# Loads and tables issued in the block of a normalisation, and experts' results fetched in six groups

**Trace summary.** One profiled execution on the slowest core, in us unless ns is written; L12 is line 12 of the kernel. 1 busy time (PEld: TensorE's weight loads), 2 busy tenths in 40 slices (PEclk: granted clock), 3 DMA queues, 4 the chain that ended last, 5 costly groups with the idle time before them and its releaser, 6 DMA issues. The chain is left out here.

```text
span 2644.7 us, 39140 instructions
## 1 busy us (share of the span) xinstructions
PE 1937.1 (73%) x12493; PEld 1393.8 (53%) x12493; DVE 1143.6 (43%) x3226; ACT 815.8 (31%) x2452; POOL 744.5 (28%) x1401
## 2 busy tenths in 40 slices
PE   4985799967998589998627650004799966997796
PEld 3324799954444435554527620004699963444696
DVE  3465111124564487775561259825211123564111
ACT  2531111101565227776101031131111112673131
POOL 0120122211453003444003347641122211552121
PEclk8986899987799789999759975555799986898698
DMA  4012899951000142221208621102799960001695
GB/s 152 24 40 81 285 332 326 326 187 37 7 13 15 35 119 57 59 59 37 80 2 283 240 53 32 23 6 80 264 337 327 326 203 23 11 14 50 218 344 197
DMA packets 246764, 350.59 MB, mean 133 GB/s; under 512 B 35063, under 2 KB 198296, under 8 KB 245813
## 3 DMA queue, kind: packets, MB, share of 16 engines
q1 hardware_dynamic: 227509, 311.25, 35.9%
q0 software_dynamic: 18784, 36.08, 4.0%
q10 hardware_dynamic: 320, 1.44, 0.4%
HBM read 290.25 MB, written 47.22 MB: 128 GB/s over the span
## 5 line engine op out<-in xcount | busy, mean ns | idle before, releaser
L1071 PEld LDWEIGHTS banks<-e_xt,w 128*128 128x128 f32 x3488 | 415.3, 195 | 6.7 <-issue 0.8
L1071 PE MATMUL banks<-e_xt,w 128*128 128x128 f32 x3488 | 416.0, 278 | 0.5 <-DMA w<-in_L_ffn_w_dram 0.5
L1084 PE MATMUL banks<-w,XN 128*128 128x256 f32 x1744 | 396.1, 379 | 0.0
L1084 PEld LDWEIGHTS banks<-w,XN 128*128 128x128 f32 x1744 | 322.2, 190 | 39.1
L1123 ACT ACTIVATE XN<-banks 128x512 f32<-128x512 f32 x180 | 107.5, 597 | 654.4 <-PE banks L1071 654.4
L1044 POOL DMA_INDIRECT expert_results<-XN,dest x121 | 119.6, 988 | 587.2 <-DVE XN L1162 480.3
L1040 POOL DMA_INDIRECT XN<-expert_rows,source x121 | 117.7, 972 | 386.6 <-POOLq L767 217.6
L1914 DVE TENSOR_REDUCE s_part_max<-banks 128x1 f32<-128x512 f32 (+1 forms) x320 | 189.5, 633 | 58.6 <-PE banks L1848 58.1
L1149 DVE COPY e_xt<-banks 128x128 f32<-128x128 f32 x194 | 47.3, 286 | 350.6 <-PE banks L1062 350.6
L1945 ACT ACTIVATE s_PT<-banks 128x512 f32<-128x512 f32 (+3 forms) x384 | 172.9, 492 | 70.0 <-PE banks L1872 62.8
L2344 PE MATMUL banks<-t_CRP,XT 128*128 128x256 bf16 x48 | 9.6, 329 | 221.4 <-DVE XT L2429 221.4
(11 more groups left out here) (426 smaller groups left out, 3532.0 us busy)
## 6 DMA issues: line engine op xcount, KB each, us to landing
w<-in_L_ffn_w_dram SPq DMA_DIRECT2D x156, 1024.0 KB, 7.2
w<-in_L_ffn_W_dram SPq DMA_DIRECT2D x38, 1024.0 KB, 8.5
w<-in_L_ffn_w_dram SPq DMA_DIRECT2D x48, 512.0 KB, 4.5
expert_rows<-XN SPq DMA_DIRECT2D x5, 2048.0 KB, 7.6
XN<-expert_results SPq DMA_DIRECT2D x16, 512.0 KB, 6.4
XT<-expert_results SPq DMA_DIRECT2D x12, 512.0 KB, 8.3
s_QS<-q_parts SPq DMA_DIRECT2D x96, 64.0 KB, 2.7
s_KS<-k_parts SPq DMA_DIRECT2D x96, 64.0 KB, 2.8
```

The costliest lines, as they stand in the source:

```text
L1071: ins = nc.tensor.matmul(ps[:, H_OUT + par * 2 + f // 4, f % 4 * P:(f % 4 + 1) * P], w1[:, u, k, f * P:(f + 1) * P], xt[:, par, k, :], sta ...
L1084: ins = nc.tensor.matmul(ps[:, Y_OUT[par], 0:D], hT[:, par, f, :], w2[:, u, f, :], start=(f == 0), stop=(f == fc - 1))
```

**Starting point.**

| | before |
|---|---|
| median of 3 runs | 2645.94 us |
| profiled execution, its time | 2646.48 us |
| profiled execution, its span | 2644.7 us |
| TensorE matmuls busy | 1937.1 us (73%) |
| VectorE busy | 1143.6 us (43%) |
| ScalarE busy | 815.8 us (31%) |
| mean granted TensorE clock | 0.836 of full speed |
| first block of attention0: SyncE issues | 16.95 to 31.65 us |
| first block of attention0: ScalarE's copies end | 20.75 us |
| `normalise` of attention0: first VectorE to last ScalarE instruction | 42.67 to 57.15 us |
| second `normalise` of block1 | 875.46 to 891.05 us |
| seven loads of self_attention: SyncE issues | 891.31 to 894.69 us |

**Task.**

```python
x = x + tanh(g_xattn[0]) * _L0_xattn_ref(_layernorm(x), ctx, ctx, Wq, Wk, Wv, Wo)
x = x + tanh(g_ffn[0])   * _L0_ffn_ref(_layernorm(x), router_w, w1, w2)       # 8 experts, 2 per token
x = x + tanh(g_xattn[1]) * _L1_xattn_ref(_layernorm(x), ctx, mask, Wq, bq, Wkv, bkv, Wo, bo)
x = x + tanh(g_ffn[1])   * _L1_ffn_ref(_layernorm(x), g1, w_qkv, w_o, g2, w_router, w1, w2)
x = x + tanh(g_xattn[2]) * _L2_xattn_ref(ctx, _layernorm(x))                  # time-warp alignment
x = x + tanh(g_ffn[2])   * _L2_ffn_ref(_layernorm(x), router_w, w1, w2)       # 8 experts, 2 per token
x = x + tanh(g_xattn[3]) * _L3_xattn_ref(_layernorm(x), ctx, ctx, mask, Wq, bq, Wk, bk, Wv, bv, Wo, bo)
x = x + tanh(g_ffn[3])   * _L3_ffn_ref(_layernorm(x), W1, b1, W2, b2, Wg, bg) # 4 experts, 1 per token

def _layernorm(x): return (x - mean(x)) / sqrt(var(x) + 1e-5)
# inside _L1_ffn_ref:
x = x + _mha(_rmsnorm(x, g1), w_qkv, w_o)      # causal self-attention
x = x + _moe(_rmsnorm(x, g2), w_router, w1, w2)
```

**Patch.**

`load_weights` no longer has a block of its own for issuing: it hands its issuing to the normalisation, which runs it on SyncE in its own block. The tables are issued in the normalisation of the first stage and no longer in the block that transposes its weights. In block1 the first `normalise` moves ahead of the small block that turns the gains, with the first load in it, and the second `normalise` carries the loads of `self_attention`. In `experts` the results are fetched and added in six groups of 1, 1, 2, 4, 4 and 4 tiles.

```diff
-    rows_in = [semaphore(f"rows_in{i}") for i in range(NT // 4)]
+    rows_in = [semaphore(f"rows_in{i}") for i in range(6)]
+    back_groups = [(0, 1), (1, 2), (2, 4), (4, 8), (8, 12), (12, NT)]
...
-        def load_weights(pairs, meanwhile=None):
-            with nc.Block() as block:
-                @block.sync
-                def _(sp):
-                    for dst, src in pairs:
-                        sp.dma_start(dst, src).then_inc(loaded, 16)
-            if meanwhile is not None:
-                meanwhile()
+        def load_weights(pairs, meanwhile):
+            def issue(sp):
+                for dst, src in pairs:
+                    sp.dma_start(dst, src).then_inc(loaded, 16)
+            meanwhile(issue)
             with nc.Block() as block:
                 @block.sync
                 def _(sp):
...
         def transpose_weights(pairs):
             with nc.Block() as block:
-                @block.sync
-                def _(sp):
-                    load_tables(sp)
-
...
                 transpose_weights([(W[i], R[i]) for i in range(4)])
-                advance((cleared, 1))
                 wq, wk, wv, wo = W
                 keys_values(KM, KT, VM, VT, wk, wv)
-                normalise(X, XN, True, 1e-5)
+                normalise(X, XN, True, 1e-5, also=load_tables)
+                advance((cleared, 1))
...
-                        for g in range(NT // 4):
+                        for g, (c0, c1) in enumerate(back_groups):
                             dve.wait_ge(rows_in[g], at(rows_in[g], 16 * ks))
                             for i in range(ks):
-                                for c in range(4 * g, 4 * g + 4):
+                                for c in range(c0, c1):
...
-                        for g in range(NT // 4):
+                        for g, (c0, c1) in enumerate(back_groups):
                             for i in range(ks):
-                                lo = 1 + i * T + g * 4 * P
-                                sp.dma_start(back[i][:, 4 * g:4 * g + 4, :], result[lo:lo + 4 * P, :].rearrange("(c p) d -> p c d", p=P)).then_inc(rows_in[g], 16)
+                                lo = 1 + i * T + c0 * P
+                                sp.dma_start(back[i][:, c0:c1, :], result[lo:lo + (c1 - c0) * P, :].rearrange("(c p) d -> p c d", p=P)).then_inc(rows_in[g], 16)
...
-                    lambda: normalise(X, XN, True, 1e-5))
+                    lambda issue: normalise(X, XN, True, 1e-5, also=issue))
...
-                             lambda: normalise(X, XN, True, 1e-5))
+                             lambda issue: normalise(X, XN, True, 1e-5, also=issue))
...
                     load_weights([(grows[:, 0, :], a["L1_ffn_g1"]), (grows[:, 1, :], a["L1_ffn_g2"]),
-                                  (wr[:, :, :], a["L1_ffn_w_router"].rearrange("(k p) e -> p k e", p=P))])
+                                  (wr[:, :, :], a["L1_ffn_w_router"].rearrange("(k p) e -> p k e", p=P))],
+                                 lambda issue: normalise(X, Z, True, 1e-5, also=issue))
...
-                    normalise(X, Z, True, 1e-5)
-                    normalise(Z, scratch, False, 1e-6, gcol=gc[:, 0, :])
-                self_attention(Z)
+                    self_attention(Z, lambda issue: normalise(Z, scratch, False, 1e-6, gcol=gc[:, 0, :], also=issue))
```

More of the change, by code:

```diff
@@ L2094, in block1, with self_attention @@
                 experts(512, weights, a["L1_ffn_w1"], a["L1_ffn_w2"], ACT.Relu, plan, gc[:, 1, :])
-        def self_attention(Z):
+        def self_attention(Z, meanwhile):
             with ExitStack() as own:
@@ L2119, in self_attention @@
                                   (cos[:, :], a["cos2"]), (sin[:, :], a["sin2"]), (causal[:, :], a["causal"]),
-                                  (spread[:, :, :], a["spread"].rearrange("p (k m) -> p k m", k=KD)), (eighth[:, :], a["eighth"])])
+                                  (spread[:, :, :], a["spread"].rearrange("p (k m) -> p k m", k=KD)), (eighth[:, :], a["eighth"])], meanwhile)
                     with nc.Block() as block:
```

**Effect.** Faster: a run takes 1.2% less time than it did.

| | before | after |
|---|---|---|
| median (4 runs each) | 2647.45 us | 2614.19 us |
| lowest to highest | 2644.48 to 2649.74 us | 2610.77 to 2622.08 us |
| ratio | | 0.9879, 95% interval 0.9851 to 0.9907 |
| span of the profiled execution | 2644.7 us | 2609.0 us |
| TensorE matmuls busy | 1937.1 us | 1928.6 us |

The kernel became 1.2% faster: the medians differ by 33.3 us, the two profiled executions by 35.7 us.

What follows compares the result with a forecast made beforehand. TensorE, busy 73% of the span, was taken to bound the kernel, with the change acting at block boundaries. Terms 10.7 + 5.6 + 4.7 + 2.6 + 8.3 + 3 = 34.9 us, from 2645.94 to 2611.0 us; range 2604 to 2620.

Steps and rivals of the forecast that it cites:

- the term for the groups: Expert layers' result fetches: a single tile lands 2 us sooner; first layer gains nothing, other three about 1 us each: 3.
- The tables: First stage, behind the weight copies: TensorE starts 11.0 us earlier, issuing sticks out of the normalisation by 0.3: net 10.7.
- The two issuing blocks ahead of cross-attentions: Before the two cross-attention normalisations: blocks cost 6.17 and 5.18 us, a bare boundary about 0.5; 5.6 and 4.7 go.
- The two loads of block1: First load beside its normalisation saves 2.6 of 3.88 us; self-attention load's 9.0 us gap keeps 0.7, so 8.3 goes.
- only the gaps go: At block boundaries: a gap waiting on SyncE or loads lies wholly on the path, as every engine starts behind it.
- The forecast's way to end slower: Over 1937 us of matmuls: shorter idle stretches lower the granted clock 2%, adding 39 us, giving 2650; slower had chance 0.02.

**Why the prediction came out near, and where it was wrong.**

The forecast was 2611 us, 34.9 us less, and 33.3 us less was measured (35.7 in the profiled executions). The main cause is the one forecast: at five places every engine waited for SyncE to issue transfers, or for small loads to land, and that waiting is now done beside a normalisation. With these moves alone, and the results fetched in four groups as before, the kernel took 2609.77 us beside 2644.27: 34.5 us less, where the forecast had given the moves 31.9. The sum was near partly by luck, since the term for the groups had the wrong sign and a gain that was left out filled the hole.

- **The tables.** Forecast: TensorE starts 11.0 us earlier behind the weight copies, and SyncE's 14.7 us of issuing stick out of the normalisation by 0.3 us, net 10.7. The first part held: 21.13 us in place of 32.35, 11.2 us. SyncE stuck out further than forecast: the projection behind the normalisation started 1.12 us behind ScalarE's last copy, where it was 0.31. But the work between didn't stay constant, as the forecast had it: the eight matmuls behind the old wait took 2.31 us and not 4.45. The projection started 11.56 us earlier, 0.2 of it because the program's first matmul came earlier. This second gain isn't certain: of seven traces without the wait four had 2.31 us and three 4.11 to 4.13, and from the weight transposes to the projection it was 40.47 us before, 29.1 to 29.3 in the four and 30.4 in the three. That is 11.2 to 11.4 or 10.1 us less, with the forecast 10.7 between them. With the tables moved alone the kernel took 2631.52 us beside 2644.27, 12.75 us less, but its interval of 8 to 16 us can't size the term.
- **The two issuing blocks ahead of cross-attentions.** Forecast 5.6 and 4.7 us. Idle time in front of the statistics fell from 6.17 to 0.51 us and from 5.18 to 0.52: right.
- **The two loads of block1.** Forecast 2.6 and 8.3 us. The first gap went from 2.97 to 0.31 us, but the wait for these loads is now a block of its own behind the normalisation and costs 0.71 us, where a bare boundary stood at 0.31: 2.3 us net. The second gap went from 8.98 to 0.68, 8.3 us as forecast. The whole way from the last addition of attention1 to the end of the 64 matmuls of the self-attention's values became 13.97 us shorter and not 10.9. The step that failed is that only the gaps go; the work between and behind them was held as constant, and it took 3.4 us less. The largest part is the 64 matmuls, 14.05 us after and 15.90 before: in the gap the granted clock had sunk to 0.50, and they started at that level. When the kernel before was given idle-time matmuls to hold the clock at 1.00, with the loads where they were, the same 64 took 14.05 us too. In the other trace that kept the wait they took 16.06 us; of six without it, five had 14.05 and one 15.74. Of the rest, 0.8 us is the first small matmuls (1.83 to 1.02 us), which took 1.02 us in two other traces with the wait in its place, so that isn't owed to the change; 0.75 us is the first normalisation, whose transposes took 5.18 us in place of 6.10.
- **The groups.** Forecast: the first layer gains nothing, the other three about 1 us each, 3 in all. This step failed in sign. With four groups put back and all else kept the kernel took 2609.77 us beside 2614.36, 4.6 us less, and no run of the one reached the other; in the layers themselves six groups cost 1.3 and 3.8 us in two traces. The forecast had taken the landing of tiles 4 to 7 as set by a bandwidth that splitting the fetches leaves alone. It doesn't: from 2 to 8 us after the first fetch the DMA engines moved 235 to 311 GB/s and not 346 to 356, and after ten us 2.4 to 2.8 MB had moved in place of 2.9 to 3.0. Tiles 4 to 7 had landed 9.5, 8.5 and 8.4 us after the first fetch in the three layers with two experts per token; now they landed after 9.9, 9.1 and 10.0 us. Since 10.2 us of additions lie behind that landing, VectorE's earlier start (2.7 us in the first layer) only lengthened its wait there (2.62 us in place of 1.04). Issuing part of the small fetches from a second engine did not help, and with VectorE's early additions taken away while the fetches stayed small the rate over the same six us was 257 to 280 GB/s. So it is the splitting of the first fetches, neither the issuing nor the additions; the rate stays low even when the small ones have landed.
- **The forecast's way to end slower**, a granted clock 2% lower because of shorter idle stretches, did not come: the mean clock went up, from 0.836 to 0.844. In block1 it was the idle stretch that lowered it.

Read from the two profiled executions: 38.4 us gained outside the expert layers' ends, where 31.9 was forecast, and 2.7 us lost in them, where 3 was to be gained. Of the 6.5 us more, block1 has 3.1 and the first stage with the routing behind it 1.5, both mostly from matmuls that ran faster; 1.4 us lie in attention1 and 0.5 spread over later stages, and what made those is open. So is what in the engines slows a fetch that starts with small pieces.

**What to carry to other kernels.**

In this kernel a block that held nothing but issuing or waiting cost its whole length, since no engine starts the next block before it ends; beside a block of compute about as long, 0.3 to 1.1 us of idle time was left. Moving it may also speed up the compute behind it, where TensorE's granted clock had fallen in the wait; here that was worth 1.85 us at one place, and didn't come in every trace. Splitting a fetch so that a consumer can start sooner pays only when the last common landing comes no later: find the piece whose landing sets the end, and take its time from a trace, not from the rate of larger fetches.

**What the runs showed of the hardware that was not expected.**

- With 4 MB fetched in 12 pieces, of which the first four were of 128 KB and the next two of 256, the DMA engines moved 235 to 311 GB/s from 2 to 8 us after the first fetch, where 8 fetches of 512 KB ran at 346 to 356 in rows of the same 1 KB.
- An issuing instruction can itself take long: the last fill took 8.55 us to issue in the first block before and 8.74 us beside the normalisation after, where the 13 issued ahead of it took 0.3 to 0.7 us each. The two fills issued right ahead of it were the same in both.
- The gain by the clock is not certain. In the trace of the changed kernel taken once more, the eight matmuls of the first stage were slow again, without any wait before them, though the window shows a granted clock of 1.00; timeline, then window:

```profile
21.77 4.11 PE L498 MATMUL banks<-CT,a0w 128*128 128x308 f32 x8 [0.71 <-PEq L468]
```

```profile
22.00:23.00 1.00, 1.00 (x3) 0.65 (x4) 0.39 (x1) 0.00 (x0) 0.00 (x0) 1.00 0.00 0
```

  In the kernel with the late additions the 64 matmuls of the self-attention took 15.74 us, at a granted clock of 0.62 and 0.53 in the first windows, though no wait for loads was left; timeline, then windows:

```profile
870.23 15.74 PE L2136 MATMUL banks<-s_w,XT 128*128 128x256 f32 x64 [2.14 <-PEq L438]
```

```profile
870.00:872.00 2.00, 1.77 (x5) 1.47 (x6) 1.76 (x2) 0.00 (x0) 1.75 (x2) 0.62 0.03 8
872.00:874.00 2.00, 2.00 (x7) 1.59 (x6) 2.00 (x2) 0.58 (x2) 2.00 (x2) 0.53 0.00 0
```

  The changed kernel's runs, 2610.77 to 2622.08 us, lie wider apart than those of the kernel before that stood beside them (2644.48 to 2649.74).
